# Second cross attention of a four-layer block computed from projected queries instead of folded weights

### What is the reference?

```python
D = 256; H = 16; DK = D // H
Q = _split_heads(x @ Wq + bq)          # x is the layer-normed input
K = _split_heads(y @ Wk + bk)          # y is the context, 4 x 64 x 256
V = _split_heads(y @ Wv + bv)
scores = jnp.einsum('bhqd,bhkd->bhqk', Q, K) * scale      # scale 0.25
scores = jnp.where(mask == 0, jnp.float32(-1000000000.0), scores)
probs = jax.nn.softmax(scores, axis=-1)
attn = jnp.einsum('bhqk,bhkd->bhqd', probs, V)
attn = attn.transpose(0, 2, 1, 3).reshape(B, S, D)
mha_out = attn @ Wo + bo
x1 = _layer_norm(x + mha_out, g1, be1)
...
```

### Which lines change?

The fold stage of the second cross attention goes, and its cross stage is replaced by one of its own. It projects keys and values from the context once, puts the keys of eight heads into a block-diagonal matrix (kh, kl: 128 x 512 per batch and half), and the values of a pair of heads into vp. Per group of four tiles it projects queries (three float32r matmuls of 512 columns for each quarter), and per tile makes the logits from them in three matmuls per half, plus a bfloat16 matmul that adds the mask row. The exponentials are turned undivided. Four tiles at a time, float32 matmuls at four column positions make the weighted values (av) and, with a matrix of ones, the sums of each head (asum); VectorE takes the reciprocal of the sums and multiplies. A float32 matmul with Wo gives the output, to which the normed x plus bias is added.

```diff
@@ -600,6 +600,419 @@
                     slots(sp, [(0, store)], TILES)
                     for s in stored:
                         sp.wait_ge(s, 16 + 8 * TILES)
+
+
+def second_cross_stage(nc, G, D):
+    CK = BATCH * KEYS
+    HQ = HEADS // KC
+    LAST = TILES + 9
+    XN = 5 * GT
+    def front_uses(s):
+        g, i = divmod(s, GT)
+        uses = []
+        if i == 0 and g + 1 < GROUPS:
+            uses += [("x", GT * (g + 1) + j) for j in range(GT)]
+        if i in (1, 2) and g + 1 < GROUPS:
+            uses.append(("q", KC * (g + 1) + i - 1))
+        if 0 <= s - 9 < TILES:
+            uses.append(("o", s - 9))
+        return uses
+
+    front = [("x", i) for i in range(GT)] + [("q", m) for m in range(KC)]
+    for s in range(LAST):
+        front += front_uses(s)
+
...
+        kh, kl = (sb(w, [P, KC, BATCH, HQ, KEYS], F32R) for w in ("kh", "kl"))
+        vp, one = sb("vp", [P, BATCH, PAIRS, 32]), sb("one", [P, 32])
+        rowm, oneb = sb("rowm", [P, BATCH, HQ, KEYS], BF16), sb("oneb", [P, P], BF16)
...
+        xn = sb("xn", [P, XN, DIM])
+        xh, xl = (sb(w, [P, 2, KC, GC], F32R) for w in ("xh", "xl"))
+        qh, ql = (sb(w, [P, 2, KC, GC], F32R) for w in ("qh", "ql"))
+        S = sb("probs", [P, 3, HID])
+        mx = sb("mx", [P, 2, HEADS])
+        pt = sb("pt", [P, 2, PAIRS, GC])
+        inv, at = sb("inv", [P, GC]), sb("at", [P, 2, KC, GC])
+        out = sb("out", [P, OUT, DIM])
+
+        fr = [ps(f"front{k}", [P, 512]) for k in range(2)]
+        sc = [ps(f"logits{h}", [P, 512]) for h in range(2)]
+        tp = [ps(f"turned{h}", [P, 512]) for h in range(2)]
+        av, asum = ps("weighted", [P, GC]), ps("sums", [P, GC])
+
...
+            @block.tensor
+            def _(pe):
+
+                def bank_of(use):
+                    u = front.index(use)
+                    if u >= 2:
+                        kind, x = front[u - 2]
+                        pe.wait_ge({"x": xl_ready, "q": ql_ready, "o": out_ready}[kind], x + 1)
+                    return fr[u % 2]
+
+                def turn_x(n):
+                    pe.wait_ge(xn_ready, n + 1)
+                    bank = bank_of(("x", n))
+                    for c in range(KC):
+                        m = pe.transpose(bank[:, c * P:(c + 1) * P], xn[:, n % XN, c * P:(c + 1) * P], G["EYE"][:])
+                    m.then_inc(x_turned, 1)
+
+                def queries(u):
+                    g, m8 = divmod(u, KC)
+                    pe.wait_ge(xl_ready, GT * g + GT)
+                    bank = bank_of(("q", u))
+                    for c in range(KC):
+                        w = slice(m8 * P, (m8 + 1) * P)
+                        m = mm3(pe, bank[:], wqh[:, c, w], wql[:, c, w], xh[:, g % 2, c], xl[:, g % 2, c],
+                                c == 0, c == KC - 1)
+                    m.then_inc(q_made, 1)
+
+                def logits(n):
+                    g, i, b = n // GT, n % GT, n // BT
+                    for h in range(2):
+                        pe.wait_ge(ql_ready, KC * g + h + 1)
+                        if n:
+                            pe.wait_ge(logits_read, 2 * n - 1 + h)
+                        t = slice(i * P, (i + 1) * P)
+                        mm3(pe, sc[h][:], qh[:, g % 2, h, t], ql[:, g % 2, h, t], kh[:, h, b], kl[:, h, b], True, False)
+                        pe.matmul(sc[h][:], oneb[:], rowm[:, b], start=False, stop=True).then_inc(logits_made, 1)
+
+                def turn_p(n):
+                    pe.wait_ge(exp_ready, n + 1)
+                    for h in range(2):
+                        if n:
+                            pe.wait_ge((p_copied_act, p_copied_dve)[h], n)
+                        for j in range(4):
+                            q = 4 * h + j
+                            m = pe.transpose(tp[h][:, j * P:(j + 1) * P], S[:, n % 3, q * P:(q + 1) * P], G["EYE"][:])
+                        m.then_inc(p_turned, 1)
+
+                def weigh(u):
+                    g, m8 = divmod(u, KC)
+                    b = g * GT // BT
+                    pe.wait_ge((p_copied_act, p_copied_dve)[m8], GT * g + GT)
+                    if u:
+                        pe.wait_ge(attended, u)
+                    for w, to in ((None, asum), (vp, av)):
+                        for j in range(4):
+                            q = 4 * m8 + j
+                            m = pe.matmul(to[32 * j:32 * j + 32, :], one[:] if w is None else vp[:, b, q, :], pt[:, g % 2, q, :],
+                                          start=True, stop=True, tile_position=(0, 32 * j))
+                    m.then_inc(weighted, 1)
+
+                def project(n):
+                    g, i = divmod(n, GT)
+                    pe.wait_ge(attended, KC * g + KC)
+                    bank = bank_of(("o", n))
+                    for c in range(KC):
+                        m = pe.matmul(bank[:, 0:DIM], at[:, g % 2, c, i * P:(i + 1) * P], wo[:, c, :],
+                                      start=c == 0, stop=c == KC - 1)
+                    m.then_inc(out_made, 1)
+
+                pe.wait_ge(k_in, 48)
+                for m8 in range(KC):
+                    for c in range(KC):
+                        m = pe.matmul(tp[m8][:, 0:CK], wk[:, c, m8 * P:(m8 + 1) * P], ctx[:, c, :], start=c == 0, stop=c == KC - 1)
+                    m.then_inc(k_made, 1)
+                pe.wait_ge(v_in, 32)
+                pe.wait_ge(ctx2_ready, 2)
+                for b in range(BATCH):
+                    if b >= 2:
+                        pe.wait_ge(vp_ready, 2 * b - 2)
+                    for c in range(KC):
+                        m = pe.matmul((av, asum)[b % 2][:, 0:DIM], ctx2[:, c, b].rearrange("p e k -> p (e k)"), wv[:, c, :],
+                                      start=c == 0, stop=c == KC - 1)
+                    m.then_inc(v_made, 1)
+                pe.wait_ge(vp_ready, 2 * BATCH)
+                pe.wait_ge(wql_ready, 1)
+                for i in range(GT):
+                    turn_x(i)
+                for m8 in range(KC):
+                    queries(m8)
+                pe.wait_ge(kl_ready, KC * HQ)
+                pe.wait_ge(row_ready, 1)
+                pe.wait_ge(o_in, 32)
+                for s in range(LAST):
+                    g, i = divmod(s, GT)
+                    if s < TILES:
+                        logits(s)
+                    if 0 <= s - 2 < TILES:
+                        turn_p(s - 2)
+                    for kind, x in front_uses(s):
+                        if kind == "x":
+                            turn_x(x)
+                        elif kind == "q":
+                            queries(x)
+                        else:
+                            project(x)
+                    if i == 3 and 0 <= g - 1 < GROUPS:
+                        weigh(KC * (g - 1))
+                    if i == 0 and 0 <= g - 2 < GROUPS:
+                        weigh(KC * (g - 2) + 1)
+
+            @block.scalar
+            def _(act):
...
+                def evict(n):
+                    if n >= 3:
+                        act.wait_ge(p_turned, 2 * n - 4)
+                    for h in range(2):
+                        act.wait_ge(logits_made, 2 * n + h + 1)
+                        act.activation(S[:, n % 3, 512 * h:512 * (h + 1)], sc[h][:], ACT.Copy, scale=0.25).then_inc(logits_read, 1)
+
+                def exps(n):
+                    act.wait_ge(shifted, n + 1)
+                    act.activation(S[:, n % 3], S[:, n % 3], ACT.Exp).then_inc(exp_ready, 1)
+
+                def copy_p(n):
+                    g, i = divmod(n, GT)
+                    act.wait_ge(p_turned, 2 * n + 1)
+                    if g >= 2 and i == 0:
+                        act.wait_ge(weighted, KC * (g - 2) + 1)
+                    act.copy(pt[:, g % 2, 0:4, i * P:(i + 1) * P], tp[0][:].rearrange("p (q t) -> p q t", q=4)).then_inc(p_copied_act, 1)
+
+                act.wait_ge(q_in, 32)
+                act.copy(wqh[:], wq[:]).then_inc(wqh_ready, 1)
+                act.wait_ge(cleared, 6)
+                for m8 in range(KC):
+                    act.wait_ge(km_ready, m8 + 1)
+                    for h in range(HQ):
+                        act.activation(kh[:, m8, :, h, :], km[:, m8].rearrange("p (b k) -> p b k", b=BATCH), ACT.Copy,
+                                       scale=sel[:, h:h + 1]).then_inc(kh_ready, 1)
+                for i in range(GT):
+                    high_x(i)
+                for m8 in range(KC):
+                    high_q(m8)
+                for s in range(LAST):
+                    g, i = divmod(s, GT)
+                    if s < TILES:
+                        evict(s)
+                    if 0 <= s - 1 < TILES:
+                        exps(s - 1)
+                    if 0 <= s - 2 < TILES:
+                        copy_p(s - 2)
+                    if g + 1 < GROUPS:
+                        if i == 0:
+                            for j in range(GT):
```

(137 more changed lines are left out.)

88 lines of the change are left out of this document (added).

### Where does the old version spend its time?

The page is one execution under the profiler, slowest core; times in us unless marked ns, Lnnn a source line. Parts: engine busy times, 40 slices in busy tenths (PEclk is TensorE's granted clock), DMA queues, the critical chain, the costliest instruction groups (busy, mean ns, idle before and its releaser), DMA issues. The chain is left out here.

```text
span 3086.4 us, 47125 instructions
## 1 busy us (share of the span) xinstructions
PE 2348.4 (76%) x14418; PEld 1775.1 (58%) x14418; DVE 2090.1 (68%) x3555; ACT 1084.0 (35%) x2096; POOL 617.6 (20%) x581
## 2 busy tenths in 40 slices
PE   5899444535799948861648999999846499999997
PEld 3688323431577737761535555555446388888886
DVE  5799699966699966657967777777256554545453
ACT  2455253501344422210525666665601322222221
POOL 4322022222322222202342333333100000000000
PEclk9999776767999979985978999999876599999999
DMA  3000000001000010000440111111093400000001
GB/s 114 1 0 0 28 0 0 1 23 34 11 15 15 16 62 14 17 4 20 137 124 24 50 43 43 42 43 29 18 189 99 150 15 15 15 15 17 13 14 55
DMA packets 138822, 117.60 MB, mean 38 GB/s; under 512 B 7444, under 2 KB 124052, under 8 KB 138388
## 3 DMA queue, kind: packets, MB, share of 16 engines
q1 hardware_dynamic: 138500, 115.29, 12.9%
q10 hardware_dynamic: 144, 0.00, 0.0%
HBM read 72.94 MB, written 42.21 MB: 37 GB/s over the span
## 5 line engine op out<-in xcount | busy, mean ns | idle before, releaser
L1766 DVE TENSOR_REDUCE attention_negmax<-attention_psum_a 128x2 f32<-128x1024 f32 (+3 forms) x384 | 348.3, 953 | 134.6 <-PE attention_psum_a L1679 78.8
L1802 ACT ACTIVATE attention_weights<-attention_psum_b 128x512 f32<-128x512 f32 (+3 forms) x768 | 321.4, 504 | 196.7 <-PE attention_psum_b L1705 194.7
L1705 PE MATMUL attention_psum_b<-attention_qT,attention_kT 64*128 64x512 f32 (+3 forms) x768 | 241.1, 420 | 24.3 <-ACT attention_qT L1792 12.2
L2252 ACT ACTIVATE moe_hf<-moe_psum_hidden 128x512 f32<-128x512 f32 x176 | 104.5, 599 | 316.2 <-PE moe_psum_hidden L114 305.3
L513 POOL TENSOR_TENSOR cross_l_probs<-cross_l_probs,cross_l_mx 128x1024 f32<-128x1024 f32 x64 | 129.8, 2029 | 388.1 <-DVE cross_l_mx L554 388.1
L1673 PE MATMUL attention_psum_a<-attention_kT,attention_qT 64*128 64x512 f32 (+3 forms) x768 | 183.7, 419 | 29.7 <-DVE attention_qT L1759 18.5
L1705 PEld LDWEIGHTS attention_psum_b<-attention_qT,attention_kT 64*128 64x128 f32 x768 | 119.4, 190 | 103.4 <-ACT attention_weights L1802 59.9
L1623 POOL TENSOR_SCALAR_AFFINE_SELECT attention_weights<-attention_weights 128x512 f32<-128x512 f32 x128 | 81.2, 635 | 421.0 <-ACT attention_weights L1802 419.6
L112 PE MATMUL cross_l_psum_out<-l_Bh,cross_l_ph 128*128 (+1 forms) x512 | 147.7, 288 | 5.2 <-DVE cross_l_pl L549 5.2
L1721 PE MATMUL attention_psum_pv<-attention_weights,attention_v_in 128*32 128x512 f32 (+3 forms) x1536 | 149.7, 508 | 1.5 <-POOL attention_weights L1623 1.5
L114 PE MATMUL cross_l_psum_out<-l_Bh,cross_l_pl 128*128 (+1 forms) x512 | 145.0, 283 | 0.0
(11 more groups left out here) (378 smaller groups left out, 6939.1 us busy)
## 6 DMA issues: line engine op xcount, KB each, us to landing
qkv<-qkv_out SPq DMA_DIRECT2D x32, 512.0 KB, 2.9
attention_qk_in<-qkv SPq DMA_DIRECT2D x16, 512.0 KB, 4.2
attention_v_in<-qkv SPq DMA_DIRECT2D x16, 512.0 KB, 4.2
attended<-attention_attended SPq DMA_DIRECT2D x32, 256.0 KB, 2.5
residual_attended<-attended SPq DMA_DIRECT2D x32, 256.0 KB, 10.0
residual_inverse<-inverse_sums SPq DMA_DIRECT2D x32, 256.0 KB, 8.6
xf_turned<-router_xs SPq DMA_DIRECT2D x32, 256.0 KB, 2.0
moe_xs<-xf_turned SPq DMA_DIRECT2D x8, 1024.0 KB, 6.3
```

Of the source, the lines that this page charges most:

```text
L1705: pe.matmul(bank[:, 0:cols.stop - cols.start], kT[q, k, h // 2, j * P:(j + 1) * P], qT[q, k, h // 2, cols], start=True, stop=True).then_in ...
L1766: v.tensor_reduce(nm[:, f, i, 2 * p:2 * p + 2], ring_a[x % 2][:, :, 0:n_cols], AX.X, ALU.max, negate=True)\
L1802: act.activation(pt[:, x % PT, h, lo:HALF], ring_b[(k + y) % 3][:, 0:HALF - lo], ACT.Exp).then_inc(b_read.sem, 1)
L2252: act.activation(hf[:, j % 2], hid[u % RING][:], ACT.Gelu).then_inc(act_read.sem, 1)
```

### How long did it take before?

| | us |
|---|---|
| median of three runs | 3081.87 (3080.17 to 3091.61) |
| profiled execution, its own time | 3088.34 |
| its span in the trace | 3086.4 |
| PE busy | 2348.4 (76%) |
| DVE (VectorE) busy | 2090.1 (68%) |
| ACT (ScalarE) busy | 1084.0 (35%) |
| POOL (GpSimd) busy | 617.6 (20%) |

### Faster or slower?

New time over old: 0.9572, so faster.

The changed kernel takes 2952.01 us (median of four runs, 2948.73 to 2954.24) against 3082.12 us (3080.17 to 3091.61): ratio 0.9572, 95% interval 0.9553 to 0.959, 130 us less. The profiled execution's span went from 3086.4 to 2949.9 us, 136.5 less; the profiled execution of the kernel before was itself 6 us above its median. Busy over the span: PE 2216.8, DVE 1960.6, ACT 1058.3, POOL 595.1 us.

The account below looks back on a forecast made before the run. The prediction took VectorE to be at the limit beside TensorE. Preparation 33, loop 221 and longer drain 6 us summed to 260 against 412 us, 152 us less: 2930 us, range 2900 to 2965 us.

Parts of the forecast that it names:

- where most of the gain comes from: Before the cross stage: the serial fold stage, 123 us, goes and a preparation of about 33 us stands in its place.
- Step 1, the preparation: Start of the new stage: loads, projections, sixteen key differences and the first group's queries take 33 us up to first logits.
- Step 2, the work of a tile: Loop of the new stage: each tile costs 5.9 us on VectorE and about 6 us on TensorE.
- TensorE's 6: Loop, per tile: TensorE's work after savings on logits and projection and additions for queries and weighted sums, about 6 us.
- the term without a number: Loop, VectorE: the 2.0 us normalisation becomes mostly shorter, with no size given.
- Step 3, VectorE or TensorE as the limit: Loop: VectorE, at 5.9 us a tile, comes to the limit beside TensorE, at about 6 us.
- Step 4, the waits: Loop: contention with GpSimd's shift and waits for the sums add 1 us a tile, making 6.9 us.
- its 260: Whole new stage: 33 us preparation, 221 us loop and 6 us longer drain sum to 260 us, against 412 us.
- The drain by itself: End of the new stage, behind the loop: the drain becomes 6 us longer.
- its 221 us: Loop of the new stage: all tiles at 6.9 us each take 221 us.
- The way to the other side: Loop: division and shared PSUM banks make a tile 11.7 us, kernel stays at 3082 us; within half a per cent: 0.02.

### Why the prediction came out as it did

The prediction was 152 us less, 2930 us, in a range of 2900 to 2965 us. Measured were 130 us less, 2952 us: right in direction, within the range, and right about where most of the gain comes from. One term of its sum, the waits, was too small, and what it said of the limiting engine was half right.

**Main cause.** Most of the gain is the fold stage, a serial stage that is no longer there and that a much shorter preparation replaces: 98.3 of 137.3 us. In the traces the stretch from the start of the fold stage to the end of the cross stage went from 411.9 to 274.6 us, 137.3 less, and the whole span fell by 136.5 (by the medians 130, as the traced execution of the kernel before was 6 us above its median). Of that, 98.3 us is the time up to the first logits (125.9 to 27.6 us). The other 39.0 us lie between the first logits and the end of the stage (286.0 to 247.1 us): a loop, up to the last tile's maximum, that is 64.3 us shorter, and a drain behind it that is 25.3 us longer. With the division alone put back on each tile's probabilities, as it was before, loop and drain took 278.7 us. So 31.6 us go with dividing the weighted values, four tiles at a time, and 7.4 us are left for all the rest of the new stage. Of the 31.6 a part can be the new order and not the work, since TensorE waited 61.7 us for the normalised probabilities in that run.

**Step 1, the preparation: 33 us, measured 27.6.** Right, a little dear. The sixteen differences that make the low parts of the keys, 0.46 us each and 7.4 us in all, are VectorE's longest piece of it.

**Step 2, the work of a tile: 5.9 us on VectorE and 6 on TensorE.** Right in both totals, one of them by luck. VectorE's instructions in loop and drain sum to 184.0 us, 5.75 a tile, and TensorE's to 198.2, 6.2 a tile. The reciprocal took the 3.35 us that the row of another stage had shown. TensorE's 6 does not follow from its own terms: 1.4 us less for the logits, 0.7 more for the queries, 1.9 less for the projection and 1 more for the weighted sums leave 6.9 of the 8.5 us a tile before. On VectorE the term without a number, that the 2.0 us normalisation gets shorter, is the largest single saving: the two normalisations of a tile took 2.2 us before and the one that is left takes 0.6. No reason was given for it; the traces show one. Before, 28 of 32 output normalisations began just behind the start of a 2.0 us subtraction on GpSimd and took 2.0 us, and the other four took 0.40 (rows in the last section). Now they come four at a time, and six of the seven fours in the loop lose 1.2 us beside a subtraction. No run changed this alone.

**Step 3, VectorE or TensorE as the limit.** Half right. The prediction had VectorE at the limit beside TensorE. Taking 43 us from VectorE (a copy for each reciprocal) gave 42 us by the medians and 39 in loop and drain; taking 29 us from TensorE (one logits matmul in place of three) gave 14, and 13 in loop and drain. So both are on the path, but TensorE's work for only half of its length. If VectorE alone held the loop, the second number would be near zero. Neither engine is full: of the 209.3 us loop VectorE works 157.8 and TensorE 174.3, where before both were busy over 90% of the stage.

**Step 4, the waits: the mis-sized term.** The sum took 1 us a tile for contention and waits and 6 us for a longer drain, 38 us on top of VectorE's work. VectorE's idle time was 51.6 us in the loop and 11.5 in the drain, 63.1 us. These 25 us, less the 5.4 us by which the preparation and the 4.8 us by which VectorE's work (184.0 against 32 x 5.9) came out better, are the 15 us by which the stage missed its 260 (274.6). Of the 51.6 us, 19.4 were waits for the logits, 11.0 for the sums, 7.2 for the projection and 13.3 for ScalarE's high halves. Two things that make waits are seen in the trace:

- The engines' queues are in order and each waits for the other behind the division. Once a group TensorE stood up to 5.1 us for the low halves of x, which stood on VectorE behind a division (29.5 us in seven waits), and VectorE then stood up to 2.3 us for sums that stood on TensorE behind that wait (11.0 us in six). Moving only the sums between the second and third transpose, with no work changed, made the loop 14.8 us shorter and the kernel 10.5 us faster. Moving the transposes and queries to other slots, again with no work changed, took the 5 us waits away and made the kernel 10 us slower, because the projection, which shares their two banks, waited instead.
- After such a wait TensorE is slow. The granted clock was 1.00 in the 8 us slice in which a 5.0 us wait begins and 0.50, that is 1.2 GHz, in the 5.3 us behind it, and sums that took 1.07 us took 1.93. The Trainium skill (TensorE: Matmul & The Clock Gate, "What's actually happening") says that the low rate is the default and activity releases it; the trace agrees, with 0.50 behind the wait and 1.00 before it.

**The drain by itself** took 37.7 us, 25.3 more than before, and not 6 more. The last four divisions stand in it one after the other, with their sums and the last projections between them, at a clock of 0.82. With copies in place of the reciprocals it took 21.4 us at a clock of 1.00: 16.3 us less, of which the reciprocals themselves are 10.7. The prediction had put all sixteen divisions into its price per tile, and four of them fall into the drain. The loop up to the last maximum was therefore shorter than its 221 us (209.3), which hid 11.7 us of the miss.

**The way to the other side,** shared banks and the division making a tile take 11.7 us, is a real mechanism of a much smaller size: the loop took 6.5 us a tile. With the transposes and queries in other slots, where the projection waited 33 us for the banks, it was still 6.9.

**What stays open.** VectorE's 19.4 us of waits for ScalarE's copy of the logits shrank to 4.9 when TensorE had fewer logits matmuls, which points to TensorE; they stayed at 19.5 when only the sums were moved, and no order was tried that takes them away. GpSimd's part in VectorE's normalisation was seen in the traces and not tried by a run. How far the low clock, and not the wait ahead of it, lengthens the loop was not separated.

### What carries over to other kernels?

When a change removes a whole stage, its length in the trace less the new preparation is a safe term of the sum (here 98 of 137 us), and VectorE's work in the new loop could be priced to 3% from rows of the same shapes in other stages. Idle time could not: where one long instruction, here a 3.35 us reciprocal, stands in an in-order queue ahead of small results that another engine needs, write down one group's order on both engines and count the waits on both sides, and count the batch of such instructions that falls into the drain. To mend such a pair of waits, fill one engine's wait with what the other needs next, and look at who shares its banks before moving anything. And when the same instruction has two durations in a trace, here 0.40 and 2.0 us, see what ran beside the long one before its time is carried over or written off.

### What did the runs show of the hardware?

A plain reciprocal on VectorE costs 3.35 us for 128x512 and 0.25 us for 128x16, 6.3 ns for each further element of a row, against 0.68 us for a copy of 128x512 from PSUM: five times a copy. Dividing per tile costs 2.7 us of VectorE (sum, reciprocal of 16, product), dividing the weighted values 2.0, so the late division wins by less than the count of divided elements, 1024 a row and tile against 256, suggests.

Where a normalisation of 128x256 stood behind the start of a GpSimd subtraction, it waited. In the kernel before, the one that began just ahead of the subtraction took 0.40 us and the one just behind its start 1.99 us. One tile's rows, as they repeat for 28 tiles:

```profile
1065.06 0.40 DVE L537 TENSOR_SCALAR cross_l_xn<-X,MEAN,RSTD 128x256 f32 x1
1065.22 2.00 POOL L513 TENSOR_TENSOR cross_l_probs<-cross_l_probs,cross_l_mx 128x1024 f32<-128x1024 f32 x1 [6.67 <-DVE cross_l_mx L554]
1065.38 1.99 DVE L570 TENSOR_SCALAR cross_l_out<-X,MEAN,RSTD 128x256 f32 x1
```

In the changed kernel four normalisations of 128x256 took 1.37 us with GpSimd idle and 2.58 us when GpSimd's 1.90 us subtraction had begun just before them:

```profile
710.46 1.37 DVE L906 TENSOR_SCALAR cross_l_xn<-X,MEAN,RSTD 128x256 f32<-128x256 f32 x4
...
805.20 1.90 POOL L883 TENSOR_TENSOR cross_l_probs<-cross_l_probs,cross_l_mx 128x1024 f32<-128x1024 f32 x1 [2.22 <-DVE cross_l_mx L926]
805.64 2.58 DVE L906 TENSOR_SCALAR cross_l_xn<-X,MEAN,RSTD 128x256 f32<-128x256 f32 x4
```

They ended at 808.22 us, 1.1 us behind the subtraction's end at 807.10, which is about three of them: as if the first had stood until then. The Trainium skill (SBUF — State Buffer, "SBUF: two separate sides") says that GpSimd and some kinds of VectorE instruction share a port pair as an exclusive lock, which the one that starts first holds for its whole instruction; the traces agree, with 1.6 us lost by the single normalisation behind a 2.00 us subtraction, none by the one ahead of it, and 1.2 us by four behind a 1.90 us one.
